# Exponents over two PSUM banks per instruction in the last attention units, and the sums of an inverse transform in another order

## The chip, the cores and the metric

One core of one Trainium2 chip. The time is device microseconds of one execution of the program. The kernel before ran three times: 878.44, 889.09 and 898.51 us, median 889.09 us. One further execution was recorded by the hardware profiler.

## The reference, cut to what matters

A decoder layer over x of 2048 positions by 256 features, with a context of 1601 positions, in float32:

```
x = layernorm(x + self_attention(x))          # 16 heads of 16 features, no projections
x = layernorm(x + cross_autocorrelation(x, ctx))
x = layernorm(x + quantized_ffn(x))

self_attention: q = x*rot, k = x*ent, v = x (per head); softmax(q k^T / 4) v
cross:  q, k, v = projections; corr = irfft(Re q Re k - i Im q Im k), mean over heads
        weights, delay = top_k(corr, 15); out = sum_k softmax(weights)_k * roll(v, delay_k); out @ Wo + bo
ffn:    per row: scale = max(|x|)/127, x_q = round(x/scale) in int8; x_q @ Wq^T * scale * w_scale + bias
```

## The kernel before, in words

The self-attention is a loop of 256 units, 16 heads of 16 key tiles (128 keys each). For one unit TensorE makes four score tiles of 128 keys by 512 queries (`scores`, L456, matmul on L467), ScalarE takes their exponents from PSUM into eight SBUF buffers, four for an even and four for an odd unit (`exps`, L760, activation on L764), and TensorE multiplies these by the values (`values`, L470, L478) and adds them up over the head's 16 units in PSUM bank 7. TensorE also makes scores 21 units ahead for the maxima (L446), which VectorE reduces (L1127). The maxima end with unit 234. From unit 237 on (score 948, `WIDE_FROM`) the scores have a ring of six PSUM banks, 1 to 6; before that, of three.

TensorE's order is written out by hand, in the loop at L546. In unit n it gives out the value products of unit n, which wait for all four exponents of unit n (L476), and then `before` 1, `middle` 2 and `behind` 1 scores; in the units 0, 1 and 3 of a head other counts hold (`BEHIND_END`), and one more score follows `turn_out`. At the head of a unit seven scores past the unit's first are given out (L545): three of the four of unit n + 1. A score waits until the exponent that read its bank last is done (L463). ScalarE takes the four exponents of a unit in order; the first also waits until the value products two units back are done (L762). At a head's first unit ScalarE copies the finished head out of bank 7 between the third and fourth exponent (`copy_out`, L768), and in the second unit TensorE turns it with four transposes (`turn_out`, L482, L487).

Behind the attention come the first normalization and the transforms of the cross part: 128-point transforms as matmuls on TensorE, 16-point ones as sums on VectorE and GpSimd. The last 16-point transform makes 16 output tiles x2 from the nine spectra z, as sums and differences of even parts E[0..8] and odd parts O[1..7]. `take` (L1392) adds the residual spectra, VectorE makes the even parts and most odd ones (L1436 to L1464), and GpSimd makes the intermediate sums F1, F2, G1, G3, SA1, SA2, SB1, SB2, SD and the part O[4] (L1037 to L1050, by the helper on L865) and then raises `sines_ready`, for which VectorE waits at L1453. Helpers give one line to many sums: L1405 for tensor_tensor, L1266 for scalar_tensor_tensor.

Then the 16 tiles go in four groups through the rest: `group_out` (L1467) makes four tiles and their moments (L1199, L1202), GpSimd makes the inverse root (`inverse_roots`, L1053, two instructions on L1057 and L865), VectorE the negated mean (L1483), ScalarE normalizes (`norm2`, L829), VectorE finds the row scale (L1513 to L1515), ScalarE rounds to int8 values (L837, L842), TensorE transposes and multiplies, VectorE scales the product (`scale_out`, L1486), GpSimd adds the residual (`with_bias`, L1063, `add_x2`), and the last normalization follows. Each engine works its instructions in program order. `link` makes an engine wait until its own last instruction has written. Group k + 2 is made inside the loop at L1503, after the row scale of group k.

Of the kernel before, what the change touches and what calls it, by code (L numbers as in the profile page):

```python
# [24 lines left out]
P = 128  # L25
# [4 lines left out]
ALU = mybir.AluOpType  # L30
# [16 lines left out]
CHUNK = 512  # L47
# [48 lines left out]
def decoder_layer(nc, A, out):  # L96
# [5 lines left out]
    def sb(off, shape, dt=F32):  # L102
        names[0] += 1
        return nc.alloc_sbuf_tensor_at(f"t{names[0]}", shape, dt, offset=base + off)
# [44 lines left out]
    y_sb = x_sb  # L149
    k_ring = [sb(o, [P, L], F32R) for o in (O_KQ, O_KQ + 16 * KB, O_RING)]  # L150
    q_ring = [sb(o, [P, L], F32R) for o in (O_KQ + 8 * KB, O_Y, O_RING + 8 * KB)]
    probs = [sb(O_P + 2 * KB * n, [P, CHUNK]) for n in range(8)]
    o_sb = [sb(O_OSB + 2 * KB * n, [P, CHUNK]) for n in range(2)]
    v_ring = [sb(O_Y + 8 * KB + 2 * KB * b, [P, NT, 32]) for b in range(RING)]
    kv = sb(O_KV, [P, NT, 2 * D])
# [63 lines left out]
    LEFT = H * UNITS  # L219
    BEHIND_END = {0: (1, 2, 0), 1: (2, 2, 1), 3: (0, 3, 0)}  # L220
    LAST_MAX = LEFT - AHEAD - 1
    WIDE_FROM = 4 * (LAST_MAX + 3)
    WIDE_RING = (1, 2, 3, 4, 5, 6)

    def ex_at(e):
# [23 lines left out]
    def S(name):  # L249
        if name not in sems:  # L250
            sems[name] = ctx.enter_context(nc.semaphore(name))
        return sems[name]
# [124 lines left out]
    def _(pe):  # L377
# [92 lines left out]
        def values(n):  # L470

            h, j = n // UNITS, n % UNITS
            if j == 0:
                pe.wait_ge(S("o_copied"), h + 1)
                pe.wait_ge(S("v_ready"), h + 1)
            pe.wait_ge(S("probs_ready"), 4 * n + 4 + EX_RING)  # L476
            for c in range(4):
                last = pe.matmul(o_ps[32 * c:32 * c + 32, :], v_ring[h % RING][:, j, :],  # L478
                                 probs[4 * (n % 2) + c][:, :], start=(j == 0), stop=(j == UNITS - 1))
            last.then_inc(S("quads_done"), 1)  # L480
# [58 lines left out]
        def next_scores(first, count):  # L539

            for e in range(first, min(first + count, 4 * LEFT)):
                scores(e // 4, e % 4)
            return first + count

        at = next_scores(4, EX_RING)  # L545
        for n in range(LEFT):  # L546
            h, j, g = n // UNITS, n % UNITS, n + AHEAD
            late = n > LAST_MAX
            mx_slot = lambda: 0 if late else use % 2
            mb = g // UNITS % RING  # L550
            before, middle, behind = (1, 2, 1) if n < UNITS else BEHIND_END.get(j, (1, 2, 1))
            values(n)
            at = next_scores(at, before)
            if j == 12 and more(n + UNITS):
                turn_maxima(h + 1, use, mx_slot(), late)
                use += 1
            if j == 1 and n > 1:
                turn_out(h - 1, (h + 1) % 2, use, mx_slot(), late)
                use += 1
                at = next_scores(at, 1)  # L560
            if more(g):
                if g % UNITS == 0:
                    pe.wait_ge(kq_loaded[mb], (g // UNITS // RING + (1 if mb >= RAW_HEADS else 0)) * (16 * LOADS))
                maxima(mb, 0, g % UNITS, use, mx_slot())
                use += 1
            at = next_scores(at, middle)
            if more(g):
                maxima(mb, 1, g % UNITS, use, mx_slot())
                use += 1
            at = next_scores(at, behind)  # L570
# [124 lines left out]
    def _(act):  # L695
# [69 lines left out]

        HIGH_PIECES = L // (2 * P)

        def copy_out(h, bank):  # L768
            act.wait_ge(S("quads_done"), (h + 1) * UNITS + 2)
            act.activation(o_sb[bank][:, :], o_ps, ACT.Copy).then_inc(S("o_copied"), 1)  # L770

        for n in range(LEFT):
            h, j = n // UNITS, n % UNITS
            for r in range(3):
                exps(n, r)
            if j == 0 and n:
                copy_out(h - 1, (h + 1) % 2)
            if 1 <= n <= 2 * HIGH_PIECES:
                kq, i = (n - 1) // HIGH_PIECES, (n - 1) % HIGH_PIECES
                last = take_high(1, kq, slice(i * 2 * P, (i + 1) * 2 * P))  # L780
                if i == HIGH_PIECES - 1:
                    last.then_inc(S("high_ready"), 1)
            exps(n, 3)
# [72 lines left out]
    def _(pool):  # L856
        chain = [0]

        def link(ins):
            chain[0] += 1  # L860
            ins.then_inc(S("pool_chain"), 1)
            pool.wait_ge(S("pool_chain"), chain[0])

        def tt(o, a, b, op):
            return pool.tensor_tensor(o, a, b, op)  # L865
# [177 lines left out]
        pool.wait_ge(S("z_sb"), 7)  # L1043
        link(tt(SA1, Z(1), Z(7), ALU.add))
        link(tt(SA2, Z(1), Z(7), ALU.subtract))
        pool.wait_ge(S("z_sb"), 9)
        link(tt(SB1, Z(3), Z(5), ALU.add))
        link(tt(SB2, Z(3), Z(5), ALU.subtract))
        link(tt(SD, SA2, SB2, ALU.add))
        link(tt(O[4], SA2, SB2, ALU.subtract))  # L1050
        pool.sem_inc(S("sines_ready"), 1)

        def inverse_roots(k, name):  # L1053
# [36 lines left out]
    def _(dve):  # L1090
        chain = [0]

        def link(ins):
            chain[0] += 1
            ins.then_inc(S("dve_chain"), 1)
            dve.wait_ge(S("dve_chain"), chain[0])
# [168 lines left out]
        def stt(o, a, by, b, op):  # L1265
            return dve.scalar_tensor_tensor(o, a, by, b, ALU.mult, op)  # L1266
# [166 lines left out]
        take(7)  # L1433
        take(8)
        dve.wait_ge(S("z_sb"), 9)
        tt(Q1, C(3), C(5), ALU.add)  # L1436
        link(tt(Q2, C(3), C(5), ALU.subtract))
        tt(V0, P1, Q1, ALU.subtract)
        tt(V1, P1, Q1, ALU.add)
        dve.tensor_scalar(V2, Q2, S1, None, ALU.mult)  # L1440
        link(dve.tensor_scalar(V3, Q2, C1, None, ALU.mult))
        stt(A1, P2, C1, V2, ALU.add)
        stt(A2, P2, S1, V3, ALU.subtract)
        stt(E[6], V0, -R2, E[2], ALU.add)
        link(tt(E[8], E[0], V1, ALU.subtract))
        stt(E[2], V0, R2, E[2], ALU.add)
        tt(E[0], E[0], V1, ALU.add)
        tt(E[7], E[1], A1, ALU.subtract)
        link(tt(E[5], E[3], A2, ALU.subtract))
        tt(E[1], E[1], A1, ALU.add)  # L1450
        tt(E[3], E[3], A2, ALU.add)

        dve.wait_ge(S("sines_ready"), 1)  # L1453
        W1, W2, H1, H3 = (y1[:, n, :] for n in range(4))
        dve.tensor_scalar(W1, SB1, C1, None, ALU.mult)
        dve.tensor_scalar(W2, SB1, S1, None, ALU.mult)
        stt(O[2], SD, R2, F2, ALU.add)
        link(stt(O[6], SD, R2, F2, ALU.subtract))
        stt(H1, SA1, S1, W1, ALU.add)
        link(stt(H3, SA1, C1, W2, ALU.subtract))  # L1460
        tt(O[1], H1, G1, ALU.add)
        tt(O[7], H1, G1, ALU.subtract)
        tt(O[3], H3, G3, ALU.add)
        link(tt(O[5], H3, G3, ALU.subtract))  # L1464


        def group_out(k):  # L1467
            for n in range(2 * k, 2 * k + 2):
                if n == 0:
                    dve.tensor_copy(x2[:, 0, :], E[0])  # L1470
                    last = dve.tensor_copy(x2[:, 1, :], E[8])
                else:
                    tt(x2[:, 2 * n, :], E[n], O[n], ALU.add)
                    last = tt(x2[:, 2 * n + 1, :], E[n], O[n], ALU.subtract)
            link(last)
            moments(x2, range(4 * k, 4 * k + 4), "var2")

        def negated_mean(k, name, done):

            g = slice(4 * k, 4 * k + 4)  # L1480
            dve.wait_ge(S(name), k + 1)
            dve.wait_ge(S(name + "_root"), k + 1)
            dve.scalar_tensor_tensor(nbias[:, g], mv[:, g, 0], -1.0, rstd[:, g], ALU.mult, ALU.mult)\  # L1483
               .then_inc(S(done), 1)
# [13 lines left out]

        link(dve.memset(per127[:, :], 1.0 / 127.0))
        group_out(0)  # L1500
        group_out(1)
        negated_mean(0, "var2", "nbias2_ready")
        for k in range(GROUPS):  # L1503
            g = slice(4 * k, 4 * k + 4)
            if k + 1 < GROUPS:
                negated_mean(k + 1, "var2", "nbias2_ready")
            if k + 1 == GROUPS - 1:
                for n in (NT - 2, NT - 1):
                    norm(x2, x2, n).then_inc(S("x2_last"), 1)
            dve.wait_ge(S("x2_ready"), min(4 * k + 4, NT - 2))  # L1510
            if k == GROUPS - 1:
                dve.wait_ge(S("x2_last"), 2)
            link(dve.tensor_reduce(amax[:, g], x2[:, g, :], AX.X, ALU.max, apply_absolute_value=True))  # L1513
            link(dve.scalar_tensor_tensor(xscale[:, g], amax[:, g], 1e-6, per127[:, :], ALU.max, ALU.mult))
            dve.reciprocal(xinv[:, g], xscale[:, g]).then_inc(S("xinv_ready"), 1)  # L1515
            if k >= 2:
                scale_out(k - 2)
            if k + 2 < GROUPS:
                group_out(k + 2)
            if k == 3:  # L1520
                moments3(0)
# [49 lines left out]
```

## Time and profile before

| what | value |
|---|---|
| three executions | 878.44, 889.09, 898.51 us |
| the profiled execution: its time, its span | 877.36 us, 875.8 us |
| busy: TensorE, VectorE, ScalarE, GpSimd | 797.7, 748.8, 625.4, 230.3 us |
| mean granted TensorE clock | 0.951 |
| 512-element exponents: count, mean of one | 1024, 602 ns |

The span is the time from the first to the last recorded instruction; 1.5 us lie around it. Busy time is the union of an engine's instructions. Instructions on ScalarE and VectorE overlap at their ends, so that the distance between two starts is shorter than one instruction's duration. Matmuls are pipelined, and their ends are modelled.

### The profile page before, as it was taken

What the parts mean: (1) busy time and instruction counts of PE and PEld (TensorE: products, weight loads), DVE (VectorE), ACT (ScalarE), POOL (GpSimd) and SP (SyncE); (2) the same over time, 40 slices, a digit from 0 to 9 for tenths busy, and PEclk for the clock granted to TensorE, in tenths of its full rate; (3) what the DMA queues carried; (4) which work ended last, traced back from release to release, by engine and by line L of the source; (5) the groups of instructions that cost most, each with busy time, mean ns of one, the idle gap of its engine ahead of it and who ended that gap; (6) DMA issues with size and microseconds to landing.
All of it is one profiled execution on the core that took longest, in us unless ns stands there. A gap on an engine that the chain in (4) does not pass through costs nothing.

```text
span 875.8 us, 12425 instructions
## 1 busy us (share of the span) xinstructions
PE 797.7 (91%) x4639; PEld 344.7 (39%) x4639; DVE 748.8 (85%) x996; ACT 625.4 (71%) x1196; POOL 230.3 (26%) x176
## 2 busy tenths in 40 slices
PE   8999998999999999999999999999999987998032
PEld 5443343333343434333433433333334322874021
DVE  7898997899999999999999999999999721988877
ACT  4539975778778787877787878778778897522065
POOL 7985064406640717000000000000000000202345
PEclk9999997999999999999999999999999999999555
DMA  9438170509050514132232314050500000000002
GB/s 241 161 149 141 26 206 37 73 3 205 5 73 5 70 21 55 28 48 38 37 45 31 55 20 64 11 73 2 74 1 2 2 2 1 1 1 0 0 1 96
DMA packets 15959, 46.04 MB, mean 53 GB/s; under 512 B 4203, under 2 KB 11131, under 8 KB 11579
## 3 DMA queue, kind: packets, MB, share of 16 engines
q1 hardware_dynamic: 15563, 44.74, 26.4%
q8 instruction: 36, 0.59, 0.3%
q10 hardware_dynamic: 336, 0.51, 0.2%
q14 instruction: 24, 0.20, 0.1%
HBM read 34.23 MB, written 10.49 MB: 51 GB/s over the span
## 4 chain that ended last, share of the span: by engine, by line
PE 81%; DVE 10%; ACT 5%; POOL 2%; issue 1%; DMA 0%; SPq 0%; DVEq 0%; POOLq 0%; ACTq 0%
PE ps L478 29%; PE ps L467 27%; PE ps L446 15%; ACT t L764 3%; PE ps L436 3%; DVE t L1405 2%; DVE t L1127 1%; PE ps L579 1%; DVE t L1266 1%; PE ps L582 1%; DVE t L1199 1%; POOL t L865 1%; PE ps L487 1%; ACT t L770 1%; PE ps L581 1%
## 5 line engine op out<-in xcount | busy, mean ns | idle before, releaser
L1127 DVE TENSOR_REDUCE t<-ps 128x1 f32<-128x1024 f32 x512 | 604.9, 1219 | 53.9 <-PE ps L446 45.5
L764 ACT ACTIVATE t<-ps 128x512 f32<-128x512 f32 x1024 | 531.9, 602 | 129.8 <-PE ps L467 127.0
L467 PE MATMUL ps<-t,t 50*128 50x512 f32 x1024 | 352.0, 446 | 2.3 <-ACT t L764 0.6
L446 PE MATMUL ps<-t,t 48*128 48x512 f32 x1024 | 301.8, 455 | 1.8 <-DVE t L1127 1.4
L478 PE MATMUL ps<-t,t 128*32 128x512 f32 x2048 | 275.3, 610 | 7.9 <-ACT t L764 7.9
L467 PEld LDWEIGHTS ps<-t,t 50*128 50x128 f32 x1024 | 160.7, 186 | 292.4 <-ACT t L764 274.9
L865 POOL TENSOR_TENSOR t<-t,t 128x256 f32<-128x256 f32 (+9 forms) x64 | 101.4, 1597 | 546.8 <-DVE t L1150 536.4
L446 PEld LDWEIGHTS ps<-t,t 48*128 48x128 f32 x1024 | 122.0, 185 | 50.5 <-DVE t L1127 25.8
L865 POOL TENSOR_TENSOR t<-t 128x512 f32<-128x512 f32 (+4 forms) x44 | 76.8, 1745 | 61.4 <-DVE t L1266 51.8
L478 PEld LDWEIGHTS ps<-t,t 128*32 128x32 f32 x2048 | 40.4, 108 | 80.5 <-ACT t L764 50.5
L681 PE MATMUL ps<-t,t 128*128 128x128 bf16 x32 | 4.1, 310 | 38.3 <-ACT t L842 38.3
L1147 DVE RECIPROCAL t<-ps 128x16 f32<-128x16 f32 x16 | 4.1, 258 | 38.3 <-PE ps L487 38.3
L829 ACT ACTIVATE t<-t,t,t 128x256 f32<-128x256 f32 x14 | 7.5, 586 | 29.9 <-DVE t L1483 29.9
L436 PE MATMUL ps<-t,t 128*128 128x512 f32 (+1 forms) x78 | 25.1, 430 | 0.0
L756 ACT ACTIVATE t<-ps 128x512 f32<-128x512 f32 (+1 forms) x13 | 7.7, 599 | 19.5 <-PE ps L436 19.5
L802 ACT ACTIVATE t<-ps 128x512 f32<-128x512 f32 x9 | 5.4, 597 | 21.6 <-PE ps L584 21.3
L681 PEld LDWEIGHTS ps<-t,t 128*128 128x128 bf16 x32 | 3.1, 141 | 40.5 <-issue 29.1
L868 POOL TENSOR_SCALAR t<-t 128x512 f32<-128x512 f32 (+2 forms) x12 | 18.6, 1551 | 0.9
L579 PE MATMUL ps<-t,t 128*128 128x256 f32 x54 | 17.9, 416 | 0.0
L582 PE MATMUL ps<-t,t 128*128 128x256 f32 x54 | 17.5, 407 | 0.0
L436 PEld LDWEIGHTS ps<-t,t 128*128 128x128 f32 (+1 forms) x78 | 12.3, 184 | 8.2 <-issue 6.9
L875 POOL TENSOR_SCALAR t<-t,t 128x2048 f32<-128x2048 f32 (+3 forms) x8 | 14.0, 1747 | 4.0 <-DMA t<-xT 3.7
(196 smaller groups left out, 417.0 us busy)
## 6 DMA issues: line engine op xcount, KB each, us to landing
t<-k_parts SPq DMA_DIRECT2D x84, 128.0 KB, 5.3
t<-q_parts SPq DMA_DIRECT2D x84, 128.0 KB, 6.5
q_parts<-t SPq DMA_DIRECT2D x4, 1024.0 KB, 6.4
k_parts<-t SPq DMA_DIRECT2D x4, 1024.0 KB, 9.3
t<-xT SPq DMA_DIRECT2D x2, 1024.0 KB, 14.8
t<-x SPq DMA_DIRECT2D x4, 512.0 KB, 12.2
layer_out<-t SPq DMA_DIRECT2D x7, 256.0 KB, 2.2
t<-tab_fwd SPq DMA_DIRECT2D x1, 1728.0 KB, 14.3
```

The source lines that it names most:

```text
L436: last = pe.matmul(ps[0:m, CTX_BANKS[t % 3], :], left[:, c, at], right[:, c, :], start=(c == 0 and i == 0), stop=(c == CT - 1 and i == 2))
L446: last = pe.matmul(mx_ps[slot][:, n, :], q_ring[b][r, tile * P:(tile + 1) * P], k_ring[b][r, k0:k0 + CHUNK], start=True, stop=True)
L467: pe.matmul(ex_bank(e), k_ring[b][r, j * P:(j + 1) * P], q_ring[b][r, c * CHUNK:(c + 1) * CHUNK], start=True, stop=True).then_inc(S("score ...
L478: last = pe.matmul(o_ps[32 * c:32 * c + 32, :], v_ring[h % RING][:, j, :], probs[4 * (n % 2) + c][:, :], start=(j == 0), stop=(j == UNITS ...
L579: pe.matmul(re, tab_fwd[:, f, 0, :], yr, start=True, stop=not odd)
L582: last = pe.matmul(im, tab_fwd[:, f, 1, :], yr, start=True, stop=not odd)
L764: act.activation(probs[4 * (n % 2) + r][:, :], ex_bank(4 * n + r), ACT.Exp).then_inc(S("probs_ready"), 1)
L865: return pool.tensor_tensor(o, a, b, op)
L868: return pool.tensor_scalar(o, a, by, None, ALU.mult)
L875: return pool.tensor_scalar(o, a, by, 1.0, ALU.mult, ALU.mult)
L1127: dve.tensor_reduce(mx[:, g // UNITS % 2, g % UNITS, half:half + 1], mx_ps[slot], AX.XY, ALU.max).then_inc(S("mx_free"), 1)
L1405: tt = lambda o, a, b, op: dve.tensor_tensor(o, a, b, op)
```

## The change: what it does

In units 237 to 255 ScalarE takes the four exponents of a unit with two instructions, each over two neighbouring banks (128 x 1024 elements). Each waits for both of its scores and counts as two exponents done. At the head's first unit the copy of the finished head stands between the two. TensorE gives out one score more at the end of unit 236, and in each unit from 237 on two and two scores behind the value products, the same in every unit of a head, so that at the head of a unit both units n and n + 1 have all their scores given out. No extra score follows `turn_out` there.

In the last inverse transform the sums SB1, SB2, SD and O[4] move from GpSimd to VectorE; GpSimd's count `sines_ready` no longer waits for the ninth spectrum. VectorE makes first the parts for E[0], E[8], E[1], E[7] and O[1], then group 0's tiles and moments, then the parts for group 1 (`second_outputs`), with group 0's negated mean among them, then group 1. O[4] to O[7] (`last_outputs`) follow the row scale of group 0, ahead of group 2.

```diff
-    probs = [sb(O_P + 2 * KB * n, [P, CHUNK]) for n in range(8)]
+    probs_all = sb(O_P, [P, 8, CHUNK])
+    probs = [probs_all[:, n, :] for n in range(8)]
...
-    WIDE_FROM = 4 * (LAST_MAX + 3)
+    WIDE_UNIT = LAST_MAX + 3
+    WIDE_FROM = 4 * WIDE_UNIT
...  # TensorE, unit loop
             before, middle, behind = (1, 2, 1) if n < UNITS else BEHIND_END.get(j, (1, 2, 1))
+            if n >= WIDE_UNIT:
+                before, middle, behind = 0, 2, 2
+            elif n == WIDE_UNIT - 1:
+                behind += 1
             values(n)
...
                 turn_out(h - 1, (h + 1) % 2, use, mx_slot(), late)
                 use += 1
-                at = next_scores(at, 1)
+                if not late:
+                    at = next_scores(at, 1)
...  # ScalarE
+        def pair(n, r):
+            if r == 0:
+                act.wait_ge(S("quads_done"), n + 1)
+            act.wait_ge(S("scores_ready"), 4 * n + r + 2)
+            b = ex_at(4 * n + r)
+            act.activation(probs_all[:, 4 * (n % 2) + r:4 * (n % 2) + r + 2, :], ps[:, b:b + 2, :], ACT.Exp)\
+               .then_inc(S("probs_ready"), 2)
...
+            if n >= WIDE_UNIT:
+                pair(n, 0)
+                if j == 0:
+                    copy_out(h - 1, (h + 1) % 2)
+                pair(n, 2)
+                continue
             for r in range(3):
                 exps(n, r)
...  # GpSimd
-        pool.wait_ge(S("z_sb"), 9)
-        link(tt(SB1, Z(3), Z(5), ALU.add))
-        link(tt(SB2, Z(3), Z(5), ALU.subtract))
-        link(tt(SD, SA2, SB2, ALU.add))
-        link(tt(O[4], SA2, SB2, ALU.subtract))
         pool.sem_inc(S("sines_ready"), 1)
...  # VectorE, behind the last take: 26 sums before (L1436 to L1464), now
+        tt(Q1, C(3), C(5), ALU.add)
+        tt(Q2, C(3), C(5), ALU.subtract)
+        link(tt(SB1, Z(3), Z(5), ALU.add))
+        tt(V1, P1, Q1, ALU.add)
+        dve.tensor_scalar(V2, Q2, S1, None, ALU.mult)
+        link(dve.tensor_scalar(W1, SB1, C1, None, ALU.mult))
+        dve.wait_ge(S("sines_ready"), 1)
+        stt(A1, P2, C1, V2, ALU.add)
+        link(tt(E[8], E[0], V1, ALU.subtract))
+        stt(H1, SA1, S1, W1, ALU.add)
+        tt(E[0], E[0], V1, ALU.add)
+        link(tt(E[7], E[1], A1, ALU.subtract))
+        tt(O[1], H1, G1, ALU.add)
+        link(tt(E[1], E[1], A1, ALU.add))
+        def second_outputs():
+            tt(V0, P1, Q1, ALU.subtract)
+            dve.tensor_scalar(V3, Q2, C1, None, ALU.mult)
+            tt(SB2, Z(3), Z(5), ALU.subtract)
+            link(dve.tensor_scalar(W2, SB1, S1, None, ALU.mult))
+            stt(A2, P2, S1, V3, ALU.subtract)
+            link(tt(SD, SA2, SB2, ALU.add))
+            negated_mean(0, "var2", "nbias2_ready")
+            link(stt(E[6], V0, -R2, E[2], ALU.add))
+            stt(H3, SA1, C1, W2, ALU.subtract)
+            stt(E[2], V0, R2, E[2], ALU.add)
+            stt(O[2], SD, R2, F2, ALU.add)
+            link(tt(E[5], E[3], A2, ALU.subtract))
+            tt(O[3], H3, G3, ALU.add)
+            link(tt(E[3], E[3], A2, ALU.add))
+        def last_outputs():
+            tt(O[4], SA2, SB2, ALU.subtract)
+            tt(O[5], H3, G3, ALU.subtract)
+            stt(O[6], SD, R2, F2, ALU.subtract)
+            link(tt(O[7], H1, G1, ALU.subtract))
...  # the groups
         group_out(0)
+        second_outputs()
         group_out(1)
-        negated_mean(0, "var2", "nbias2_ready")
         for k in range(GROUPS):
...
             if k >= 2:
                 scale_out(k - 2)
+            if k == 0:
+                last_outputs()
             if k + 2 < GROUPS:
                 group_out(k + 2)
```

## Rows read from the trace of the kernel before

**Rows 1.** The page: the chain that ended last, by engine; the granted clock in 40 slices

```profile
PE 81%; DVE 10%; ACT 5%; POOL 2%; issue 1%; DMA 0%; SPq 0%; DVEq 0%; POOLq 0%; ACTq 0%
...
PEclk9999997999999999999999999999999999999555
```

**Rows 2.** Windows by stage: stretch, length, busy us and count of each engine, clock, DMA

```profile
698.91:738.64 39.73, 31.82 (x219) 8.70 (x218) 5.74 (x18) 37.49 (x73) 0.73 (x1) 1.00 0.01 2
738.64:798.70 60.06, 54.82 (x244) 44.11 (x245) 46.88 (x193) 22.78 (x48) 7.33 (x9) 0.94 0.00 1
...
810.59:821.65 11.06, 0.00 (x0) 0.00 (x0) 10.79 (x26) 0.00 (x0) 3.25 (x4) 0.53 0.00 1
...
832.65:875.80 43.15, 11.67 (x64) 7.26 (x64) 33.31 (x93) 26.93 (x48) 21.56 (x18) 0.50 0.14 49
```

**Rows 3.** Timeline, one late unit: start, length, instruction, count, idle before and releaser

```profile
716.20 1.57 ACT L764 ACTIVATE t<-ps 128x512 f32<-128x512 f32 x3
...
717.65 0.62 ACT L764 ACTIVATE t<-ps 128x512 f32<-128x512 f32 x1
717.85 0.73 PE L467 MATMUL ps<-t,t 50*128 50x512 f32 x4
...
718.38 0.60 ACT L764 ACTIVATE t<-ps 128x512 f32<-128x512 f32 x1
...
719.03 1.07 PE L478 MATMUL ps<-t,t 128*32 128x512 f32 x8 [0.45 <-ACT t L764]
720.02 0.73 PE L467 MATMUL ps<-t,t 50*128 50x512 f32 x4
```

**Rows 4.** Groups of ScalarE by shape, whole span: count, busy us, mean ns, idle before

```profile
L764 ACT ACTIVATE t<-ps 128x512 f32<-128x512 f32 x1024 | 531.9, 602 | 129.8 <-PE ps L467 127.0
...
L846 ACT ACTIVATE t<-ps 128x1024 bf16<-128x1024 bf16 x4 | 4.1, 1024 | 2.6 <-PE ps L681 2.5
...
L804 ACT ACTIVATE t<-ps 128x256 f32<-128x256 f32 x9 | 3.4, 377 | 0.0
```

**Rows 5.** Timeline of ScalarE and TensorE, the late head's first two units

```profile
704.54 0.63 ACT L770 ACTIVATE t<-ps 128x512 f32<-128x512 f32 x1
...
709.41 0.66 PE L487 MATMUL ps<-t,t 128*128 128x128 f32 x4
709.99 0.73 PE L467 MATMUL ps<-t,t 50*128 50x512 f32 x4
710.66 1.06 PE L478 MATMUL ps<-t,t 128*32 128x512 f32 x8
```

**Rows 6.** Timeline of VectorE, from the last sums to group 2's tiles

```profile
810.59 1.29 DVE L1405 TENSOR_TENSOR t<-t 128x256 f32<-128x256 f32 x2
...
820.16 1.43 DVE L1405 TENSOR_TENSOR t<-t,t 128x256 f32<-128x256 f32 x4
821.65 0.06 DVE L1499 MEMSET t<- 128x4 f32 x1
...
824.68 1.40 DVE L1405 TENSOR_TENSOR t<-t,t 128x256 f32<-128x256 f32 x4
...
829.48 0.16 DVE L1483 SCALAR_TENSOR_TENSOR t<-t,t 128x4 f32<-128x4 f32 x1 [1.50 <-POOL t L865]
830.12 1.22 DVE L1513 TENSOR_REDUCE t<-t 128x4 f32<-128x1024 f32 x1 [0.48 <-ACT t L829]
831.38 1.15 DVE L1514 SCALAR_TENSOR_TENSOR t<-t,t 128x4 f32<-128x4 f32 x1
...
832.65 1.40 DVE L1405 TENSOR_TENSOR t<-t,t 128x256 f32<-128x256 f32 x4
...
848.77 0.16 DVE L1514 SCALAR_TENSOR_TENSOR t<-t,t 128x4 f32<-128x4 f32 x1
```

**Rows 7.** Timeline of GpSimd, same stretch

```profile
810.70 3.48 POOL L865 TENSOR_TENSOR t<-t 128x256 f32<-128x256 f32 x4 [0.76 <-DVE t L1266]
...
830.16 2.34 POOL L865 TENSOR_TENSOR t<-t,t 128x1024 f32<-128x1024 f32 x1 [0.79 <-ACT t L829]
```

More of the change, by code:

```diff
@@ L1435, in _ @@
         dve.wait_ge(S("z_sb"), 9)
+        Z = lambda f: z[:, f, 1, :]
+        W1, W2, H1, H3 = (y1[:, n, :] for n in range(4))
         tt(Q1, C(3), C(5), ALU.add)
-        link(tt(Q2, C(3), C(5), ALU.subtract))
-        tt(V0, P1, Q1, ALU.subtract)
+        tt(Q2, C(3), C(5), ALU.subtract)
+        link(tt(SB1, Z(3), Z(5), ALU.add))
         tt(V1, P1, Q1, ALU.add)
         dve.tensor_scalar(V2, Q2, S1, None, ALU.mult)
-        link(dve.tensor_scalar(V3, Q2, C1, None, ALU.mult))
+        link(dve.tensor_scalar(W1, SB1, C1, None, ALU.mult))
@@ L1442, in _ @@
+        dve.wait_ge(S("sines_ready"), 1)
         stt(A1, P2, C1, V2, ALU.add)
-        stt(A2, P2, S1, V3, ALU.subtract)
-        stt(E[6], V0, -R2, E[2], ALU.add)
         link(tt(E[8], E[0], V1, ALU.subtract))
-        stt(E[2], V0, R2, E[2], ALU.add)
+        stt(H1, SA1, S1, W1, ALU.add)
         tt(E[0], E[0], V1, ALU.add)
[L1448 to L1460, printed above, removed]
-        tt(O[1], H1, G1, ALU.add)
-        tt(O[7], H1, G1, ALU.subtract)
-        tt(O[3], H3, G3, ALU.add)
-        link(tt(O[5], H3, G3, ALU.subtract))
+        link(tt(E[7], E[1], A1, ALU.subtract))
```

## The prediction

> **What bounds the kernel now.** I read the chain of waits first: 81% of it lies on TensorE, 10% on VectorE and 5% on ScalarE [rows 1]. A change to ScalarE's exponents and to VectorE's sums can therefore pay only where these engines, and not TensorE, end the wait last, so next came the windows by stage [rows 2]. The change touches two stretches. In the late units, from the value products of unit 237 at 698.91 us to those of unit 255 at 738.64 us (18 unit lengths), ScalarE is busy 37.49 of 39.73 us and TensorE 31.82. From 810.59 us VectorE is busy 10.79 of 11.06 us and TensorE not at all. Between them lie 60 us of transforms with TensorE busy 54.82; nothing is edited there, and they shift with what comes before.
>
> Then the timeline of one late unit [rows 3]. It is not simply ScalarE's work. Four exponents start at 716.20 and the next four at 718.38: 2.18 us a unit. The first three of them start 0.48 us apart (716.20 to 717.65 is three steps), though one lasts 0.60: neighbours overlap by 0.12. But between the fourth's start point and its predecessor 0.73 us pass, because its score comes late. The reader is to see a ring: the exponent that starts at 718.38 ends at about 718.98, the value products start at 719.03, the scores behind them 0.99 later, and the exponent for the first of these 0.53 after its score. 0.60 + 0.05 + 0.99 + 0.53 = 2.17, the whole unit. The fourth score of unit n + 1 stands behind the value products of unit n, which wait for all the exponents of unit n.
>
> Last came the timelines of VectorE and GpSimd behind the sums [rows 6, 7]. VectorE works without a gap from 810.59 to the tiles of group 0 at 821.75, which follow the small set at 821.65; then it stands 1.50 us for GpSimd's inverse root of group 1, 0.48 for ScalarE, and the tiny L1514 lasts 1.15 us. That one ends at 832.53, just as GpSimd's 1024-element sum ends (830.16 + 2.34); the same instruction alone lasts 0.16 at 848.77.
>
> **The late units, part by part.** *The order of scores.* With unit n + 1 scored before the value products of unit n start, the ring spans two units: products, 0.99; first two scores of unit n + 2, 0.53 and some 0.05 for the second bank; so its first pair can start 1.6 us after unit n's last pair ended, and ScalarE meanwhile has the two pairs of unit n + 1 to do. If these take longer than 1.6 us, ScalarE alone sets the pace. Three pairs of banks are enough: the scores that reuse a pair's banks stand behind the products in the queue, and by then that pair is done. Those two scores wait for the first pair of unit n + 1 ahead of the products of n + 1, which need that pair anyway, so the wait costs nothing.
>
> *The price of a two-bank exponent.* No row shows one. From one bank, 256 elements last 377 ns and 512 last 602, so 512 more would add 450: 1.05 us; the copy of 1024 bfloat16 elements from one bank lasts 1.02 [rows 4]. I take 1.04, less the overlap of 0.12: 0.92 from start to start, 1.84 a unit, above the 1.6 of the ring. The saving is 0.34 in 18 units, 6.1 us. The lower end is TensorE's own pace, 0.99 for products to scores and 0.67 from scores to products (709.99 to 710.66) [rows 3, 5], 1.66 a unit, a saving of 9.4. The upper end is a second bank that costs as much as the first: 1.20, less the overlap 1.08 a pair, no saving; without the overlap 2.41 a unit, 4.1 us lost. I stand near the copy, which has the same element count and the same source memory.
>
> The Trainium skill, page "ScalarE: Activation LUTs", section "What ACT_TABLE_LOAD costs", gives 186 ns plus 0.833 ns per element for an activation with fixed scale and bias, and an overlap of about 93 ns for neighbours. By that a pair would be 1039 ns long and 946 apart, a unit 1.89, and the saving 5.2 in place of 6.1; the rows have 602 where it gives 613, and a larger overlap, so the rows' price stands.
>
> *The disturbances.* The 18 units hold 39.73 - 18 x 2.18 = 0.5 us of disturbance now. After, at unit 240 the copy stands between two pairs and waits for the products of unit 239, which end about 1.1 us after the pair they waited for, 0.2 after the first pair of 240: 0.2, the copy's 0.63 less 0.12 [rows 5], and a lost overlap of 0.1 make 0.8. At unit 241 the four transposes push the scores back by 0.58 (709.41 to 709.99); slack is 1.84 - 1.6 = 0.2, so 0.4 is lost. Together 1.2 against 0.5. The stretch saves 6.1 - 0.7 = 5.4 us. Entry costs nothing: the score added in unit 236 waits for the first pair of unit 237, but the next products wait for both pairs.
>
> **The sums, part by part.** Between 810.59 and 821.65 26 sums run; the new order has 13 before group 0. GpSimd's four last sums (810.70 to 814.18) [rows 7] are gone from beside them. That matters: beside them two sums last 1.29 together, and four sums without company 1.43 [rows 6]. Without company a two-input sum steps 0.34, a one-input one about 0.2, a link adds 0.14. Eleven, two and five of these make 3.7 + 0.4 + 0.7 = 4.8 us, and group 0 starts at 815.5 with the small set, not 821.75: 6.25 early. That is not the gain, since the rest has to be done elsewhere. Group 0 takes 2.93 (821.75 to 824.68), until 818.4; its root is ready 1.5 later, at 819.9. The first half of `second_outputs` takes 2.0, until 820.45, so the mean of group 0 no longer waits, and ScalarE's four normalizations are over by 823, far ahead of need. The second half, seven sums and three links, takes 2.8, until 823.35; group 1 takes 3.3 (824.68 to 829.48 before, less the 1.50 of waiting), until 826.65. Now the root of group 1 is what VectorE waits for, 1.5 us as before, until 828.15. The row maximum ends at 829.5. GpSimd's 1024-element sum, behind that root in GpSimd's queue, starts at 828.15 and ends at 830.5, and L1514 is held until then. The reciprocal is out at 830.6 against 832.65, 2.0 early. Then `last_outputs` takes 1.5, and group 2 starts at 832.1 against 832.65: 0.55 us early. All behind it hangs on VectorE's queue and shifts by that; ScalarE, 2 us early there, only waits.
>
> The Trainium skill, page "SBUF — State Buffer", section "Who interferes with whom", says that a VectorE instruction with two SBUF inputs and a GpSimd one that reads SBUF take one shared port in turn, and the later waits until the first is done. Rows 6 and 7 agree (1.15 against 0.16). Were there no such hold at L1514, this part would gain 1.5; were the early sums no faster for the missing neighbour, it would lose 1.4. These are its bounds. With four sums more on VectorE it cannot gain much more unless stalls vanish.
>
> **Sum.** 5.4 + 0.55, about 6.0 us. On the profiled execution, 877.36, that gives 871.4; on the median shown, 889.09, 883.1. The four executions spread over 21 us and the profiled one is the lowest; their mean is 885.9. I forecast 880, the mean less 6.0.
>
> **Rivals.** *Two banks cost twice one, without overlap.* The mechanism is a start-up paid per bank; the place is ScalarE's two pairs a unit. A unit then lasts 2.41, 4.1 us lost and 0.7 for the disturbances, 0.55 gained behind: 4 us slower, 890. It decides once pairs start more than 1.09 us apart. The 1024-element copy speaks against it, but that lies in one bank. 0.07.
> *The ring stays shorter than I think.* If the second score of a pair, or the turn-over between engines, comes 0.3 us later, 1.9 to 2.1 a unit remain, and with the sums some 2 to 4 us are saved: 883. That scores run two banks at a time now (four in 0.73) speaks against it. 0.15.
> *The port hold moves or vanishes and TensorE sets the pace.* The 1.66 unit and the 1.5 of the sums give 9.4 + 1.5 - 0.7, some 10 us: 876. It asks for a pair below 0.83, shorter than any 1024-element row. 0.06.
> *The sums lose.* 1.4 us lost behind, 5.4 gained ahead: 4.0 saved, 882. 0.1. My forecast keeps 0.62.
>
> **Range and chances.** Every case stays within 1.2% of the time before. 2% is about what a measurement of this kernel can tell from no change, and the three executions themselves lie 2.3% apart, with slices at less than the full clock in the profile [rows 1]. So the range is set by that spread: from the profiled execution less 10, 867, to the slowest one less 6, 892. Chances: faster by over 2% 0.10, within 0.87, slower 0.03; the outer two come from the spread, weighted to the side of the gain.
>
> **What would show it.** Late units 1.84 us apart, pairs about 1.04 long and 0.92 apart, no wait of ScalarE except at units 240, 241 and 243. Pairs 1.2 long or units above 2.1 refute the price. Behind the sums: 6 us less before group 0's tiles, the mean of group 0 without a wait, 1.5 us of waiting before group 1's, L1514 still above 0.8 us long, group 2 only about half a microsecond earlier than the late units alone explain. A change over 2% either way would make it all wrong.

## The result, and the profile after

The changed kernel takes 0.9935 of the time before, 95% interval 0.9912 to 0.9958: some 5.7 us less, with 6.0 forecast. Three of the six executions of the changed kernel took 870.93 to 871.98 us and three, at a lower mean clock (0.920 to 0.927 against 0.955 to 0.957), 893.48 to 898.89 us; the ratio leaves the longer ones of both kernels out, while the medians of six, 882.73 and 883.77 us, hold them and hardly differ. The profiled execution has a granted clock of 0.74 and 0.71 in its first two stretches of 50 us (before: 1.00 in both). So its span, 893.4 us, is not compared with 875.8; stages behind the start are.

First the groups of ScalarE by shape, changed kernel: count, busy us, mean ns of one, idle before.

```profile
L771 ACT ACTIVATE t<-ps 128x512 f32<-128x512 f32 x948 | 492.4, 602 | 125.4 <-PE ps L469 124.0
L781 ACT ACTIVATE t<-ps 128x1024 f32<-128x1024 f32 x38 | 35.3, 1043 | 1.0 <-PE ps L469 1.0
```

A two-bank exponent lasts 1.043 us, where 1.04 was taken between the copy's 1.02 and the step's 1.05 [rows 4]; 512 elements more cost 441 ns, where the rows led to 450, and the second bank adds nothing to that. Now late units, as [rows 3]; ScalarE's lines come from narrow windows.

```profile
740.69 1.97 ACT L781 ACTIVATE t<-ps 128x1024 f32<-128x1024 f32 x2
...
740.88 1.07 PE L480 MATMUL ps<-t,t 128*32 128x512 f32 x8
...
741.61 1.96 ACT L781 ACTIVATE t<-ps 128x1024 f32<-128x1024 f32 x2
...
742.52 1.97 ACT L781 ACTIVATE t<-ps 128x1024 f32<-128x1024 f32 x2
742.71 1.07 PE L480 MATMUL ps<-t,t 128*32 128x512 f32 x8
```

Pairs start 0.92 apart (740.69, 741.61, 742.52), without a wait on ScalarE; units start 1.83 apart (740.88, 742.71), before 2.18. The stretch as a whole, and the stages that answer to [rows 2]: length, busy of TensorE, its loads, VectorE, ScalarE and GpSimd, clock, DMA.

```profile
719.29:753.71 34.42, 30.96 (x216) 8.34 (x216) 5.74 (x18) 33.72 (x37) 0.73 (x1) 1.00 0.01 2
753.71:813.78 60.07, 54.83 (x244) 44.13 (x245) 46.92 (x193) 22.79 (x48) 7.34 (x9) 0.94 0.00 1
825.67:830.42 4.75, 0.00 (x0) 0.00 (x0) 4.54 (x13) 0.00 (x0) 0.00 (x0) 0.57 0.00 0
```

From the value products of unit 237 to those of 255: 34.42 us, before 39.73. The transforms behind take 60.07, before 60.06. Then 13 sums take 4.75 us instead of 26 in 11.06. So far all is as forecast. The end is not. VectorE and GpSimd, changed kernel, groups 0 to 2 (as [rows 6, 7]):

```profile
830.42 0.06 DVE L1526 MEMSET t<- 128x4 f32 x1
...
835.76 0.16 DVE L1510 SCALAR_TENSOR_TENSOR t<-t,t 128x4 f32<-128x4 f32 x1 [0.38 <-DVE t L1422]
...
843.40 2.23 DVE L1510 SCALAR_TENSOR_TENSOR t<-t,t 128x4 f32<-128x4 f32 x1 [1.55 <-POOL t L887]
845.54 1.21 DVE L1540 TENSOR_REDUCE t<-t 128x4 f32<-128x1024 f32 x1
846.78 0.16 DVE L1541 SCALAR_TENSOR_TENSOR t<-t,t 128x4 f32<-128x4 f32 x1
846.98 0.18 DVE L1542 RECIPROCAL t<-t 128x4 f32<-128x4 f32 x1
...
853.35 2.23 DVE L1510 SCALAR_TENSOR_TENSOR t<-t,t 128x4 f32<-128x4 f32 x1 [1.54 <-POOL t L887]
...
842.25 3.35 POOL L887 TENSOR_TENSOR t<-t,t 128x4 f32<-128x4 f32 x2
...
843.26 2.34 POOL L887 TENSOR_TENSOR t<-t,t 128x1024 f32<-128x1024 f32 x1
```

L1510, the negated mean, works on four elements and lasts 2.23 us, for group 1 and again for group 2; before it lasted 0.16 [rows 6]. GpSimd's first line holds two instructions, the root of group 1 (about 1.04) and, straight behind, the 1024-element sum; the second line is that sum alone, from a narrow window. It starts at 843.26, 0.14 ahead of L1510, and ends at 845.60. L1510 ends with it, and only then does the row maximum start. Before, the hold fell on L1514, the scale behind the row maximum, and ran partly beside the maximum.

### The profile page after: what moved, and what is told of

Its sections match the earlier page's. It is cut to its first block, busy times and chain, and to the rows that moved or that the text cites. A ratio compares the mean times of both kernels' runs of the same rounds, so it can differ in the third digit from the quotient of the medians.

```text
span 893.4 us, 12406 instructions
## 1 busy us (share of the span) xinstructions
PE 815.9 (91%) x4639; PEld 352.8 (39%) x4639; DVE 751.7 (84%) x1000; ACT 621.5 (70%) x1158; POOL 227.0 (25%) x172
## 4 chain that ended last, share of the span: by engine, by line
PE 80%; DVE 10%; ACT 5%; issue 2%; POOL 2%; DMA 0%; SPq 0%; DVEq 0%; ACTq 0%; POOLq 0%
PE ps L480 27%; PE ps L469 26%; PE ps L448 16%; PE ps L438 4%; ACT t L781 2%; DVE t L1422 2%; PE ps L586 1%; DVE t L1144 1%; DVE t L1283 1%; PE ps L589 1%; POOL t L887 1%; DVE t L1216 1%; PE ps L489 1%; ACT t L771 1%; ACT t L786 1%
## 5 line engine op out<-in xcount | busy, mean ns | idle before, releaser
L771 ACT ACTIVATE t<-ps 128x512 f32<-128x512 f32 x948 | 492.4, 602 | 125.4 <-PE ps L469 124.0
L448 PE MATMUL ps<-t,t 48*128 48x512 f32 x1024 | 306.3, 465 | 2.9 <-DVE t L1144 1.5
L887 POOL TENSOR_TENSOR t<-t 128x512 f32<-128x512 f32 (+4 forms) x40 | 73.6, 1839 | 60.4 <-DVE t L1283 51.2
L438 PE MATMUL ps<-t,t 128*128 128x512 f32 (+1 forms) x78 | 40.3, 647 | 0.0
L781 ACT ACTIVATE t<-ps 128x1024 f32<-128x1024 f32 x38 | 35.3, 1043 | 1.0 <-PE ps L469 1.0
L438 PEld LDWEIGHTS ps<-t,t 128*128 128x128 f32 (+1 forms) x78 | 19.9, 293 | 14.1 <-issue 7.7
L824 ACT ACTIVATE t<-ps 128x512 f32<-128x512 f32 x9 | 5.4, 597 | 21.7 <-PE ps L591 21.4
L859 ACT ACTIVATE t<-t,t 128x256 f32<-128x256 f32 x16 | 6.8, 496 | 17.4 <-DVE t L1542 17.4
L586 PE MATMUL ps<-t,t 128*128 128x256 f32 x54 | 17.9, 416 | 0.0
```

The source lines that it names most:

```text
L438: last = pe.matmul(ps[0:m, CTX_BANKS[t % 3], :], left[:, c, at], right[:, c, :], start=(c == 0 and i == 0), stop=(c == CT - 1 and i == 2))
L448: last = pe.matmul(mx_ps[slot][:, n, :], q_ring[b][r, tile * P:(tile + 1) * P], k_ring[b][r, k0:k0 + CHUNK], start=True, stop=True)
L586: pe.matmul(re, tab_fwd[:, f, 0, :], yr, start=True, stop=not odd)
L771: act.activation(probs[4 * (n % 2) + r][:, :], ex_bank(4 * n + r), ACT.Exp).then_inc(S("probs_ready"), 1)
L781: act.activation(probs_all[:, 4 * (n % 2) + r:4 * (n % 2) + r + 2, :], ps[:, b:b + 2, :], ACT.Exp)\
```

## Experiments

Each profile is cut at the same four marks, so that what the change touches is separated from what it does not: the value products of units 236 and 255, the first of the last sums (810.59 before) and the start of VectorE's last instructions, the normalizations of the last two tiles. Lengths in us; the ratio is to the kernel before, with its interval.

| kernel | 236 to 255 | transforms | last sums to VectorE's end | ratio |
|---|---|---|---|---|
| before | 42.07 | 71.95 | 61.09 | 1 |
| changed | 37.08 | 71.96 | 63.07 | 0.9935 (0.9912 to 0.9958) |
| changed, again | 37.07 | 70.79 | 63.00 | 0.9940 (0.9904 to 0.9977) |
| late_only | 37.09 | 70.79 | 61.09 | 0.9943 (0.9906 to 0.9980) |
| sums_only | 42.08 | 69.90 | 63.02 | 1.0021 (0.9987 to 1.0055) |
| bias_later | 37.09 | 70.26 | 61.24 | 0.9944 (0.9908 to 0.9979) |
| order_only | 38.58 | 69.90 | 61.10 | 0.9943 (0.9903 to 0.9984) |
| pairs_only | 60.92 | 73.6 | 61.1 | 1.0131 (1.0061 to 1.0201) |
| port_free | 37.07 | 70.27 | 55.73 | 0.9851 (0.9804 to 0.9899) |
| late_port_free | 37.08 | 71.94 | 56.34 | 0.9853 (0.9800 to 0.9906) |

The lengths of the touched stages repeat within 0.1 us; the ratios, with intervals of about 0.4% to 0.7% either side, can tell 5 us from nothing, but not 2.

**The changed kernel once more.** No edit.

> The changed kernel once more, for a profile with a start like the one of before. Theory: three parts add up to the 6 us: the late units give 5.0 (from the products of unit 236 to those of 255: 37.08 us against 42.07), the end from the last sums gives back 2.5 (67.7 against 65.25 us from the first of the last sums to the end of the span), and some 3.5 come from the first 150 us, which the change does not touch, through a shorter stretch at half clock (13.65 us of it in the profile of before). Rival: the end in the recorded execution was disturbed, and in another it is no longer than before, 65 us; then nothing is left to explain at the start. Expected: 871 us; by the theory the end again 67.5 to 68 us.

The end is the same again: 63.00, and 67.95 us from the first last sum to the end of the span. The recorded end was no accident, and the rival falls. What the marks account for is 5.0 gained and 2.0 lost, 3.0 us; the ratio says 5.3, with an interval from 2.0 to 8.4, which takes in 3.0. The theory's third part, 3.5 us from a start that is shorter, does not show in this profile: the products of unit 236 start at 695.89 us, in the kernel before at 696.57. What makes up the rest stays open; the clock at the start, which can move a time by as much, is looked at below.

**The two parts apart.** late_only is the diff without its parts on GpSimd and on VectorE's sums, sums_only these alone.

> The late units alone changed (scores two units ahead, exponents over two banks); the sums as before. Theory: 5.0 us of the late units stay and the 2.5 lost at the end are not lost: ratio to before 0.994 by the late units alone, 0.990 if the start at half clock is shorter here too, time 869 to 873. Rival (the sums gain and the late units give the rest): 873 or more, slower than the changed kernel.

> The order of the sums alone changed; the late units as before. Theory: slower than before by about 2 to 2.5 us, because GpSimd's 1024-element sum now starts just behind the root and holds VectorE's 4-element L1510 for 2.2 us twice, before the row maximum and not beside it. 879.5 to 880. Rival, as predicted: 0.5 us faster than before, 877.

The late units alone have the whole 5.0 us, with the end of before. The sums alone have the longer end, 63.02 (63.07 and 63.00 in the changed kernel), and are no faster in the ratio: 1.0021, 1.8 us slower at its middle. The interval takes in no change, so the loss rests on the marks. The predicted 0.5 us gain is refuted by 1.9 to 2.0 us lost in the same stage, in three profiles.

**The hold moved back.** In `with_bias` of the changed kernel:

```
             pool.wait_ge(S("x2_ready"), min(4 * k + 4, NT - 2))
+            if k + 1 < GROUPS:
+                pool.wait_ge(S("nbias2_ready"), k + 2)
```

> The changed kernel, and GpSimd's 1024-element sum of group k waits besides until the negated mean of group k + 1 is done. Theory: L1510 falls from 2.23 to 0.16 us for groups 1 and 2, the hold moves to L1541 behind the row maximum (about 1.1 us), and each of the two groups comes out 0.9 to 1.1 us sooner: 2 us off the changed kernel, 869. Rival: the hold only changes its place and costs the same, 871.

VectorE and GpSimd at group 1, in this kernel:

```profile
821.56 0.16 DVE L1512 SCALAR_TENSOR_TENSOR t<-t,t 128x4 f32<-128x4 f32 x1 [1.55 <-POOL t L887]
821.64 1.21 DVE L1542 TENSOR_REDUCE t<-t 128x4 f32<-128x1024 f32 x1
822.88 1.34 DVE L1543 SCALAR_TENSOR_TENSOR t<-t,t 128x4 f32<-128x4 f32 x1
824.26 0.18 DVE L1544 RECIPROCAL t<-t 128x4 f32<-128x4 f32 x1
...
821.87 2.35 POOL L887 TENSOR_TENSOR t<-t,t 128x1024 f32<-128x1024 f32 x1 [0.41 <-DVE t L1512]
```

The mean is back at 0.16; the scale behind the maximum waits instead, and ends at 824.22, when GpSimd's sum ends (821.87 + 2.35). The stage falls from 63.0 to 61.24, 1.8 us, where the theory had 2. The ratio does not resolve it. The stage stays 0.15 above that of the kernel before, though the prediction, with just this hold, had 0.55 below: the sum starts 0.31 behind the mean (821.56, 821.87), not together with it, and the hold ends that much later, in two groups.

**Order and width apart.** order_only keeps the exponents of 512 elements, pairs_only keeps the order of before.

```
order_only, on late_only:    -  if n >= WIDE_UNIT: pair(n, 0) ...     (four exps as before)
pairs_only, on late_only:    -  if n >= WIDE_UNIT: before, middle, behind = 0, 2, 2 ...
```

> Against the kernel before, in the late units only the order of the scores is changed (two units ahead); the exponents stay at 512 elements, and the sums are as before. Theory (a ring through the value products set 2.18 us a unit, and the order breaks it): units fall to what four exponents take back to back, 4 x 0.485 = 1.94 us, and the late units give some 3 to 3.5 of the 5.0 us. Rival (the wide instruction is what pays): units stay at 2.18 us, time as before, 877.

> Against the kernel before, only the exponents of two banks; the order of the scores stays (seven ahead), the sums as before. Theory: the second pair of a unit waits for a score behind the products of the unit before, so the ring is 0.05 + 0.99 + 0.53 + 1.04 = 2.61 us a unit, 0.43 more than before in 18 units: 7 to 8 us slower than before, 885. Rival (the wide instruction alone pays): units of 1.84, 5 us faster, 872.5.

The timeline of ScalarE and TensorE in order_only:

```profile
707.66 14.81 ACT L771 ACTIVATE t<-ps 128x512 f32<-128x512 f32 x30
...
712.73 1.06 PE L480 MATMUL ps<-t,t 128*32 128x512 f32 x8 [0.23 <-ACT t L771]
713.72 0.73 PE L469 MATMUL ps<-t,t 50*128 50x512 f32 x4
714.69 1.07 PE L480 MATMUL ps<-t,t 128*32 128x512 f32 x8 [0.23 <-ACT t L771]
```

Thirty exponents in 14.81 us without a gap: 0.49 apart, units of 1.96. The order alone is worth 3.5 of the 5.0 us; the width adds 1.5, what is left once ScalarE sets the pace. The timeline of ScalarE in the first wide units of pairs_only:

```profile
701.56 1.94 ACT L776 ACTIVATE t<-ps 128x1024 f32<-128x1024 f32 x2 [0.57 <-PE ps L469]
704.23 1.94 ACT L776 ACTIVATE t<-ps 128x1024 f32<-128x1024 f32 x2 [0.73 <-PE ps L469]
```

And windows of pairs_only over the stretch, columns as above, the clock last but two:

```profile
700.00:706.00 6.00, 4.80 (x34) 1.35 (x33) 0.28 (x1) 4.70 (x5) 0.00 (x0) 1.00 0.02 5
708.00:724.00 16.00, 14.42 (x57) 4.00 (x61) 3.66 (x12) 8.95 (x10) 0.72 (x1) 0.50 0.00 1
726.00:740.00 14.00, 9.32 (x68) 2.27 (x60) 0.07 (x1) 10.45 (x11) 0.00 (x0) 1.00 0.00 1
744.00:760.00 16.00, 12.74 (x49) 2.71 (x47) 0.00 (x0) 7.94 (x9) 0.00 (x0) 0.50 0.00 1
```

At full clock the pairs come 2.67 us a unit (701.56 to 704.23), with ScalarE idle 0.73 for a score: the ring with the longer instruction in it, 2.61 expected. The loss is more than the 7 to 8 us of the ring, 18.9 us in the stretch of this profile, because the granted clock went twice from full (2.4 GHz) to half (1.2 GHz), and units then last 3.83. Before that TensorE had been busy for 4.80 of 6.00 us and for 9.32 of 14.00. The ratio, 1.0131, says some 11 us, with an interval from 5 to 18; it rests on four executions, of which the profiled one is the longest. The wide instruction without the order is a loss; the rival falls.

**No holds.** port_free is the changed kernel with GpSimd's sums of x2 and bias cut into halves, each placed by a wait; late_port_free does so with the old order of the sums, where the halves of group 0 stand beside row maximum 0 and beside the moments of group 2.

```
+  inverse_roots(0);  wait tiles_made 2;  with_bias(0, half 0)      # beside the moments of group 1
+  inverse_roots(1);  wait nbias2_ready 2; with_bias(0, half 1)     # beside row maximum 0
+  inverse_roots(2);  wait nbias2_ready 3; with_bias(1, half 0);  wait tiles_made 4;  with_bias(1, half 1)
+  inverse_roots(3);  wait x2_last 2; with_bias(2, half 0);  wait xinv_ready 3; with_bias(2, half 1);  add_x2(0)
+  wait xinv_ready 4; with_bias(3, both halves);  add_x2(1)          # behind the last row scale
```

> The changed kernel with GpSimd's 1024-element sums of x2 and the bias cut into halves of 512 elements, each placed beside a VectorE instruction with one SBUF input (moments, row maximum, scaling from PSUM), and the last one behind the last row scale. Theory (the end is made long by the holds of VectorE's two-input instructions while GpSimd sums): L1510 and L1541 at 0.2 us in all groups in place of up to 2.3; the last row scale comes 5 to 6 us sooner than in the kernel before, and the end with it. 5.0 of the late units and some 5 here: ratio to before 0.988, 867. Rival (the waits are for something else than GpSimd's sum): they stay, 870 to 872.

> The late units changed and the sums in the order of before, with GpSimd's sums halved and placed as in the run port_free. Tells what the new order of the sums is worth when no hold blocks it. Theory: group 2 starts within 0.5 us of where it does with the new order, as four sums more on VectorE eat the 2 us by which the row scale of group 0 comes sooner: 867 to 868, within 1 us of port_free. Rival (the new order pays once the holds are gone): 2 us slower than port_free.

port_free, VectorE at groups 1, 2 and 3:

```profile
821.13 0.16 DVE L1524 SCALAR_TENSOR_TENSOR t<-t,t 128x4 f32<-128x4 f32 x1 [1.55 <-POOL t L887]
821.21 1.21 DVE L1554 TENSOR_REDUCE t<-t 128x4 f32<-128x1024 f32 x1
822.46 0.20 DVE L1555 SCALAR_TENSOR_TENSOR t<-t,t 128x4 f32<-128x4 f32 x1
...
835.79 0.73 DVE L1236 TENSOR_SCALAR t<-t,t,t 128x256 f32<-128x256 f32 x2
836.44 1.21 DVE L1554 TENSOR_REDUCE t<-t 128x4 f32<-128x1024 f32 x1
...
842.11 0.16 DVE L1555 SCALAR_TENSOR_TENSOR t<-t,t 128x4 f32<-128x4 f32 x1
```

In the four groups no negated mean and no row scale lasts over 0.20, and the stage is 55.73, 7.3 less than in the changed kernel and 5.4 less than before. One hold is left behind the groups: a negated mean of the last normalization lasts 1.82 us (before 1.24). Ratio 0.9851: with late_port_free, 0.9853, this is the fastest version, ahead of the changed kernel and of the kernel before. late_port_free is 0.6 us behind in the stage: with these holds gone, the new order of the sums is worth about what the prediction gave it, 0.55, in one profile of each.

## Why the prediction was right, and where it was wrong

**The ring: right.** 2.17 us a unit through the fourth score was the reading on which all rests; order_only breaks it and gets ScalarE's own 1.96, pairs_only lengthens it and gets 2.67.

**The price of two banks: right.** 1.043 for the 1.04 taken, 0.92 apart; units 1.83 for 1.84. The Trainium skill, page "ScalarE: Activation LUTs", section "What ACT_TABLE_LOAD costs", gives 186 ns plus 0.833 ns per element, for 1024 elements an estimate of 1039 ns, with which the 1043 measured agree; its overlap of 93 ns is less than the 0.12 us measured. The rivals "Two banks cost twice one" and "TensorE sets the pace" are out.

**The disturbances: right in size, one missed.** The 18 units took 34.42 us, where the terms give 34.3 (18 x 1.84 + 1.2), a saving of 5.3 for 5.4. "Entry costs nothing" failed: the products of unit 236 to those of 237 take 2.66 us, before 2.34. The second pair of unit 237 needs a score that stands behind the products of unit 236, the old ring once more; order_only, without the long instruction, takes 2.35. So 5.0 in all.

**The sums: wrong in sign.** The working holds up to the mean of group 1: group 0's tiles 4.75 us behind the first sum for 4.8 taken; group 1's wait 1.55 for 1.5. The step that failed is "GpSimd's 1024-element sum ... starts at 828.15 and ends at 830.5, and L1514 is held until then", which let the mean and the row maximum go ahead of the hold. The sum's start was right, 17.59 us behind the first sum for 17.56; but it follows its own root without a hand-over, and the mean, which has to see the root first, comes 0.14 later. The mean, which has two SBUF inputs as L1514 has, is held, and the maximum with it. That costs 2.0 us instead of gaining 0.55. In the kernel before, the sum waited for ScalarE's normalization and came too late to hold the mean: at group 1 by 0.68 us [rows 6, 7], at group 2 by 0.01.

```profile
837.45 0.16 DVE L1483 SCALAR_TENSOR_TENSOR t<-t,t 128x4 f32<-128x4 f32 x1 [1.54 <-POOL t L865]
...
837.46 2.36 POOL L865 TENSOR_TENSOR t<-t,t 128x1024 f32<-128x1024 f32 x1
```

The change brought ScalarE forward, as the prediction said, and the prediction did not ask what GpSimd would then do sooner. bias_later and port_free show it. The rival "The sums lose" (0.1) had the sign, and the loss lies outside the stated bounds, 1.5 gained to 1.4 lost; but its reason, early sums that are no faster without company, did not come true: they took 4.75 for 4.8.

**The total: right by luck in part.** The terms as measured give 5.0 - 2.0 = 3.0 us, 0.9966. That lies inside the second measurement's interval and just outside the first's, which rested on three executions of the changed kernel. So the sums and the entry took some 3 us from the 6.0 forecast, and the ratio holds about as much again that the marks do not account for; whether that is scatter or has a cause is not shown. The forecast time, 880 us, a mean less 6.0, is near the median of six, 882.73, but none of the six executions lies within 8 us of it. One thing can move a time by some microseconds where nothing was changed: at the start the granted clock varies from execution to execution. Windows over the first 200 us, the clock last but two, first of the kernel before:

```profile
0.00:200.00 200.00, 192.97 (x1021) 84.24 (x1025) 174.03 (x168) 138.37 (x258) 102.74 (x61) 0.97 0.46 115
```

Of late_only:

```profile
0.00:200.00 200.00, 192.43 (x1042) 84.06 (x1042) 176.92 (x171) 140.83 (x262) 102.66 (x61) 0.99 0.46 117
```

Of the changed kernel, its profiled execution:

```profile
0.00:200.00 200.00, 191.98 (x898) 84.89 (x900) 156.14 (x149) 122.13 (x226) 102.48 (x61) 0.85 0.45 113
```

At 0.97, 0.99 and 0.85 the products of unit 236 start at 696.57, 693.64 and 716.63 us, though the instructions up to there are the same. In the seven other profiles they start between 693.75 and 699.97, in sums_only, whose attention is that of before, at 699.42. In the second measurement the executions behind the ratio of the changed kernel run from 870.92 us (mean clock 0.955) to 879.36 (0.945). Whether the change itself has a part in the start's clock was not settled: no kernel separates the two, and these profiles give no sign of it.

## What to carry to other kernels

Where an engine's busy share is high but its instructions do not start evenly, look for the ring through its partner before making its instructions cheaper: the order of the queue was worth 3.5 us, the wider instruction 1.5 on top, and the wider instruction alone cost 19 in its profile, some 11 by its ratio. When work is brought forward, follow every engine that waits for it: GpSimd's freed sum moved 2 us ahead and stood on a four-element instruction behind which the rest of VectorE's queue waits. Beside GpSimd's sums belong VectorE instructions that they do not hold: in port_free the moments (1.41 us) and the row maximum (1.21) lasted no longer beside them, while a negated mean, a row scale and the two normalizations were held in the runs above.

## What the hardware showed that was not expected

A four-element VectorE instruction with two SBUF inputs was held 2.1 us, the rest of a GpSimd sum, and two normalizations of 256 elements lasted 0.73 us together in port_free, where the changed kernel has 2.77. An exponent over two PSUM banks ran at the price of its elements (1043 ns for 1024, 602 for 512). In pairs_only the granted clock fell to half in the midst of the attention, which cost more than the waits that came before it: 18.9 us in its profile, where the ring alone asks for 7 to 8.
